# Finding the first edge of every 128 nodes by search, counting degrees by matmul, and reading x once in a graph network kernel

**Profile.** One profiled execution on the slowest core, in us unless ns is written; L12 is line 12 of the kernel. 1 busy time (PEld: TensorE's weight loads), 2 busy tenths in 40 slices (PEclk: granted clock), 3 DMA queues, 4 the chain that ended last, 5 costly groups with the idle time before them and its releaser, 6 DMA issues.

```text
span 5555.1 us, 73213 instructions
## 1 busy us (share of the span) xinstructions
PE 3685.1 (66%) x20059; PEld 2145.5 (39%) x20059; DVE 3823.6 (69%) x3882; ACT 1145.9 (21%) x1912; POOL 2347.5 (42%) x2400
## 2 busy tenths in 40 slices
PE   0000004888896676776775488876999999947777
PEld 0000002545454344444453355542333333336666
DVE  3433363777766277777677477776999999957776
ACT  0111001222222132322232111121111111113333
POOL 2777506544420733333300776606666666500000
PEclk9999999777756788888886566568999999979999
DMA  7321296767663554454441577742222222158886
GB/s 127 67 53 33 41 298 137 191 175 183 177 171 114 120 150 126 137 150 127 132 144 63 147 210 213 210 152 70 64 54 64 54 63 63 43 135 212 213 204 170
DMA packets 1358302, 730.29 MB, mean 131 GB/s; under 512 B 1267945, under 2 KB 1272288, under 8 KB 1357844
## 3 DMA queue, kind: packets, MB, share of 16 engines
q1 hardware_dynamic: 1088884, 612.41, 40.7%
q0 software_dynamic: 75664, 71.40, 6.3%
q10 hardware_dynamic: 193536, 44.13, 4.0%
HBM read 456.40 MB, written 279.74 MB: 133 GB/s over the span
## 4 chain that ended last, share of the span: by engine, by line
PE 33%; DVE 26%; issue 15%; POOL 9%; DMA 5%; SPq 4%; ACT 3%; ACTq 3%; DVEq 1%; POOLq 0%
DVE C L2313 8%; PE PS L1171 8%; POOL degree_d L861 7%; PE PS L1168 6%; PE PS L1184 3%; PE PS L1187 3%; DVE X L2142 3%; DMA messages_d<-GR 3%; POOL GR L869 2%; PE PS L1370 2%; PE PS L1207 2%; ACTq L1575 2%; DVE PS L2151 2%; DVE H L1839 2%; DVE A L2167 2%
## 5 line engine op out<-in xcount | busy, mean ns | idle before, releaser
L869 POOL DMA_INDIRECT GR<-h_odd,ix x1176 | 1139.7, 969 | 1261.2 <-issue 697.2
L869 POOL DMA_INDIRECT GR<-h_even,ix x784 | 786.7, 1003 | 971.5 <-DVEq L2102 734.7
L2313 DVE SCALAR_TENSOR_TENSOR C<-X,relcol,PS 128x896 f32<-128x896 f32 x896 | 962.2, 1140 | 61.7 <-PE PS L1370 29.7
L1370 PE MATMUL PS<-C,WR 128*64 128x512 f32 x3584 | 860.9, 606 | 18.1 <-DVE C L2313 16.1
L2112 DVE TENSOR_TENSOR A<-PS,local 128x512 f32<-128x512 f32 x784 | 520.8, 688 | 245.0 <-PE PS L1171 119.0
L1519 ACT ACTIVATE TT<-PS 128x512 f32<-128x512 f32 x448 | 243.7, 544 | 1252.6 <-PE PS L1171 1042.0
L861 POOL DMA_INDIRECT degree_d<-GR,wx x392 | 400.4, 1022 | 200.3 <-issue 119.2
L1827 DVE TENSOR_REDUCE st<-H 128x14 f32<-128x896 f32 x280 | 290.7, 1080 | 274.4 <-ACT H L1407 268.0
L1171 PE MATMUL PS<-A 128*64 128x128 f32 x3136 | 365.3, 348 | 161.9 <-DMA A<-messages_d 84.7
L1370 PEld LDWEIGHTS PS<-C,WR 128*64 128x64 f32 x3584 | 213.5, 136 | 539.3 <-DVE C L2313 392.2
L1171 PE MATMUL PS<-A,WIN 128*64 128x128 f32 x3136 | 372.3, 354 | 68.3 <-DVE A L2112 56.3
(11 more groups left out here) (253 smaller groups left out, 5542.1 us busy)
## 6 DMA issues: line engine op xcount, KB each, us to landing
x_stream<-X SPq DMA_DIRECT2D x84, 896.0 KB, 3.8
X<-x_stream SPq DMA_DIRECT2D x84, 896.0 KB
X<-in_x SPq DMA_DIRECT2D x81, 896.0 KB
h_even<-H SPq DMA_DIRECT2D x56, 896.0 KB, 6.5
messages_d<-GR SPq DMA_DIRECT2D x112, 448.0 KB
h_odd<-H SPq DMA_DIRECT2D x56, 896.0 KB, 5.7
H<-h_odd SPq DMA_DIRECT2D x56, 896.0 KB
A<-messages_d SPq DMA_DIRECT2D x896, 32.0 KB
```

Source lines behind the costliest of these rows:

```text
L869: pool.indirect_dma_start(G[s][:, j * D:(j + 1) * D], None, SOURCE[phase], bass.IndirectOffsetOnAxis(ap=ix[s][:, j:j + 1], axis=0)).then_i ...
L1370: ins = nc.tensor.matmul(to[half * D:(half + 1) * D, :], weights, mask[:, lo:lo + SPLIT], start=r == 0, stop=r == RP - 1 + side)
L2313: v.scalar_tensor_tensor(out=to, in0=kinds, scalar=relcol[:, r:r + 1], in1=(TPS, TPD)[side][:, 0:CW], op0=ALU.is_equal, op1=ALU.mult).then ...
```

**Old kernel.**

| | before |
|---|---|
| median of 3 runs | 5555.94 us |
| profiled execution | 5556.8 us, span 5555.1 us |
| mean granted TensorE clock | 0.842 |
| busy: PE / DVE / ACT / POOL | 66% / 69% / 21% / 42% |

**Reference program.**

```python
edge_index = jnp.stack([src, dst])
h = jnp.maximum(_layernorm(x, axis=-1), 0.0)
x = x + _L0_gnn_ref(h, L0_gnn_W, L0_gnn_b, edge_index)
...
def gcn_conv(x, W, b, edge_index, n_nodes):
    h = x @ W
    ...
    deg = jax.ops.segment_sum(jnp.ones(s.shape, dtype=h.dtype), d, num_segments=n_nodes)
    deg_inv_sqrt = jnp.where(deg > 0, deg ** (-0.5), 0.0)
    norm = deg_inv_sqrt[s] * deg_inv_sqrt[d]
    msgs = h[s] * norm[:, None]
    out = jax.ops.segment_sum(msgs, d, num_segments=n_nodes)
```

**Patch.** The phase "stats0" is gone: norm0 computes sum, squares, deviation and scaled rows from one read of x. The window starts no longer come from degrees: the first destination of each of 128 parts of the edges is compared with the window's number, the part found is gathered (7 indirect DMAs of 392 numbers a row) and compared again. Window destinations are gathered before the degrees exist. In the branch that `even` selects, degrees are now counted: for each window of 128 nodes VectorE makes the 128x128 zero-one matrix (four at a time, 128x512), and TensorE multiplies it with one column of ones (784 products of one column). The scatters stay in the other branch.

```diff
-PHASES = [("degree", 7), ("stats0", 7), ("norm0", 7), ("edge0", 7), ("node0", 7), ("edge1", 7), ("node1", 7),
+PHASES = [("degree", 7), ("norm0", 7), ("edge0", 7), ("node0", 7), ("edge1", 7), ("node1", 7),
...
-        dst_w = dram("dst_by_start", [EPAD // START, P], i32)
+        dst_w = dram("dst_by_start", [EPAD // START, ROW], i32)
+        dst_p = dram("dst_by_part", [P, EF], i32)
...
-        FEED = {"stats0": [(X, x)], "norm0": [(X, x)], "node0": [(X, x), (A, agg), (H, h_even)],
+        FEED = {"norm0": [(X, x)], "node0": [(X, x), (A, agg), (H, h_even)],
...
+                table(dst_w, bass.AP(tensor=dst_from.tensor, offset=dst_from.offset + FRONT, ap=[[START, EPAD // START], [1, ROW]]), tables_in)
+                table(dst_p, dst_from[FRONT:FRONT + EPAD].rearrange("(p i) -> p i", i=EF), tables_in)
...
-            def load_for_stats(k, s, i):
-                if i is None or i >= SLOTS:
-
-                    sp.wait_ge(centered.sem, centered.value("stats0", k - 1, 2 * (s + 1)))
-                load_rows(X, x, "stats0", k, s, i)
-
-            rotate(sp, [(load_for_stats, 0, 0)])
-
-
-            scatters_landed("degree")
-            sp.dma_start(rdeg[:, :].rearrange("p (b i) -> p b i", i=NI),
-                         deg_d.rearrange("(b p i) o -> p b (i o)", p=P, i=NI)).then_inc(flat_in, 16)
+            def degrees_from_scatters():
+                scatters_landed("degree")
+                sp.dma_start(rdeg[:, :].rearrange("p (b i) -> p b i", i=NI),
+                             deg_d.rearrange("(b p i) o -> p b (i o)", p=P, i=NI)).then_inc(degrees_in, 16)
+
+            sp.wait_ge(even_in, 1)
+            layer(sp, lambda: sp.sem_inc(passed, 1), degrees_from_scatters)
...
-            rotate(pool, [(scatter("degree", 1, deg_d), 0, 0)])
+            pool.wait_ge(parts_known, 1)
+            for t in range(7):
+                pool.indirect_dma_start(part_rows[:, t * EF:(t + 1) * EF].bitcast(i32), None, dst_p,
+                                        bass.IndirectOffsetOnAxis(ap=part_i[0:WT, t:t + 1], axis=0)).then_inc(part_rows_in, 16)
+            pool.wait_ge(starts_ready, 1)
+            for t in range(7):
+                pool.indirect_dma_start(window_dstf[:, t * ROW:(t + 1) * ROW].bitcast(i32), None, dst_w,
+                                        bass.IndirectOffsetOnAxis(ap=row_of[0:WT, t:t + 1], axis=0)).then_inc(window_dst_in, 16)
+            pool.wait_ge(even_in, 1)
+            layer(pool, lambda: pool.sem_inc(passed, 1), lambda: rotate(pool, [(scatter("degree", 1, deg_d), 0, 0)]))
...
+
+            pe.wait_ge(search_in, 1)
+            nc.tensor.matmul(OP[3][:, 0:P], ones[:, :], first_diag, start=True, stop=True).then_inc(search_out, 1)
...
+            pe.wait_ge(search_in, 2)
+            nc.tensor.matmul(OP[2][:, 0:4 * WT], ones[0:WT, :], starts_diag[:, 0:4 * WT], start=True, stop=True)
+            nc.tensor.matmul(OP[3][:, 0:3 * WT], ones[0:WT, :], starts_diag[:, 4 * WT:], start=True, stop=True).then_inc(search_out, 1)
             flat_turns(2)
-
-            pe.wait_ge(counts_in, 1)
-            for a in range(2):
-                ins = nc.tensor.matmul(OP[a][:, 0:WINDOWS // 2], ones[:, :], rdeg[:, a * (WINDOWS // 2):(a + 1) * (WINDOWS // 2)],
-                                       start=True, stop=True)
-            ins.then_inc(counts_out, 1)
-            pe.wait_ge(counts_in, 2)
+            pe.wait_ge(search_in, 3)
+            nc.tensor.matmul(MP[1][:, 0:7], ones[0:WT, :], fits_f[0:WT, :], start=True, stop=True).then_inc(search_out, 1)
             for t in range(7):
                 at = t % 4 * WT
-                ins = nc.tensor.transpose(OP[t // 4][:, at:at + WT], window_dstf[:, t * P:(t + 1) * P], ident[0:WT, 0:WT])
-            ins.then_inc(counts_out, 1)
+                ins = nc.tensor.transpose(OP[t // 4][:, at:at + WT], window_dstf[:, t * ROW:t * ROW + P], ident[0:WT, 0:WT])
+            ins.then_inc(search_out, 1)
             pe.wait_ge(even_in, 1)
+
+            def counts(k, s, i):
+                if i is None or i >= SLOTS:
+                    pe.wait_ge(counts_taken.sem, counts_taken.value("degree", k, s - 3))
+                for g in range(GROUPS):
+                    pe.wait_ge(onehot_ready.sem, onehot_ready.value("degree", k, GROUPS * s + g + 1))
+                    for t in range(GW4):
+                        at = g * GW4 + t
+                        ins = nc.tensor.matmul(COUNTS[s][:, at:at + 1], ONEHOT[ONCE[g]][:, t * P:(t + 1) * P], ones[:, 0:1], start=True, stop=True)
+                    ins.then_inc(onehot_used.sem, 1)
+
+            layer(pe, lambda: rotate(pe, [(counts, 0, 0)]), lambda: pe.sem_inc(passed, 1))
...
+            step(v.tensor_scalar(first_i, ew[:, 0:1].bitcast(i32), 7, None, ALU.arith_shift_right))
+            step(v.tensor_copy(first_w, first_i))
+            step(v.tensor_scalar(first_diag, ident[:, :], first_w, None, ALU.mult))
+            dve.sem_inc(search_in, 1)
+            dve.wait_ge(search_out, 1)
+            step(v.tensor_tensor(below, OP[3][:, 0:P].unsqueeze(1).broadcast_to([P, 7, P]), window_no.unsqueeze(2).broadcast_to([P, 7, P]),
+                                 ALU.is_lt))
+            step(v.tensor_reduce(part_f, below, AX.X, ALU.add))
+            step(v.tensor_scalar(part_f, part_f, -1.0, 0.0, ALU.add, ALU.max))
+            step(v.tensor_copy(part_i, part_f))
+            dve.sem_inc(parts_known, 1)
...
+            dve.wait_ge(part_rows_in, 16 * 7)
+            in_part = part_rows.rearrange("p (t e) -> p t e", e=EF)
+            step(v.tensor_copy(part_rows, part_rows.bitcast(i32)))
+            step(v.tensor_tensor(in_part, in_part, window_at[0:WT, :].unsqueeze(2).broadcast_to([WT, 7, EF]), ALU.is_lt))
+            step(v.tensor_reduce(start_f[0:WT, :], in_part, AX.X, ALU.add))
+            step(v.scalar_tensor_tensor(out=start_f[0:WT, :], in0=part_f[0:WT, :], scalar=float(EF), in1=start_f[0:WT, :],
+                                        op0=ALU.mult, op1=ALU.add))
+            step(v.tensor_scalar(start_f[0:WT, :], start_f[0:WT, :], float(E), 1.0 / START, ALU.min, ALU.mult))
+            step(v.tensor_copy(row_of[0:WT, :], start_f[0:WT, :]))
+            step(v.tensor_copy(whole_f[0:WT, :], row_of[0:WT, :]))
+            step(v.tensor_tensor(over_f[0:WT, :], whole_f[0:WT, :], start_f[0:WT, :], ALU.is_gt))
+            step(v.tensor_tensor(whole_f[0:WT, :], whole_f[0:WT, :], over_f[0:WT, :], ALU.subtract))
+            step(v.tensor_copy(row_of[0:WT, :], whole_f[0:WT, :]))
+            dve.sem_inc(starts_ready, 1)
+            step(v.tensor_tensor(starts_diag.rearrange("p (t w) -> p t w", w=WT), ident[0:WT, 0:WT].unsqueeze(1).broadcast_to([WT, 7, WT]),
+                                 whole_f[0:WT, :].unsqueeze(2).broadcast_to([WT, 7, WT]), ALU.mult))
+            dve.sem_inc(search_in, 1)
+
+            step(v.tensor_copy(lead_f, lead))
+            for a in range(1, WT // NI):
+                step(v.tensor_scalar(later, lane, float(a * NI), float(GE), ALU.is_ge, ALU.mult))
+                step(v.tensor_scalar(lead_f, lead_f, later, None, ALU.add))
+            step(v.scalar_tensor_tensor(out=lead_f[0:WT, :], in0=whole_f[0:WT, :], scalar=-float(START), in1=lead_f[0:WT, :],
+                                        op0=ALU.mult, op1=ALU.add))
+            step(v.tensor_scalar(lead_f, lead_f, 0.0, None, ALU.is_ge))
+            step(v.tensor_scalar(window_end, window_end, float(N), None, ALU.min))
+            dve.wait_ge(search_out, 2)
+            step(v.tensor_scalar(starts[:, 0:4 * WT], OP[2][96:97, 0:4 * WT], float(START), None, ALU.mult))
+            step(v.tensor_scalar(starts[:, 4 * WT:], OP[3][96:97, 0:3 * WT], float(START), None, ALU.mult))
+            step(v.tensor_copy(first_at, starts))
...
-            def stats_center(k, s, i):
-                block_ready("stats0", k, s, i)
-                center(X[s], s, nodes(sums_t, k * 4 + s))
-
-            def stats_variance(k, s, i):
-                variance("stats0", k, s, s + 1)
-
-            def stats_rstd(k, s, i):
-                dve.wait_ge(std_ready.sem, std_ready.value("stats0", k, s + 1))
-                step(v.reciprocal(nodes(rstd_t, k * 4 + s), spread_of(s, 1)))
-
-            dve.wait_ge(flat_in, 32)
-            rotate(dve, [(degree, 0, 2), (stats_variance, 1, VARIANCE_STEPS), (stats_center, 0, CENTER_STEPS),
-                         (stats_rstd, 1, 1)], step)
-            dve.wait_ge(flat_in, 48)
-            dve.sem_inc(counts_in, 1)
-            dve.wait_ge(counts_out, 1)
-            half = WINDOWS // 2
-            step(v.tensor_tensor_scan(ends[:, 0:half], f3[:, :], OP[0][:, 0:half], 0.0, ALU.mult, ALU.add))
-            step(v.tensor_tensor_scan(ends[:, half:], f3[:, :], OP[1][:, 0:half], ends[:, half - 1:half], ALU.mult, ALU.add))
-            step(v.tensor_scalar(ends[:, PADDED:], ends[:, PADDED:], -float(EPAD - E), None, ALU.add))
-            step.also(v.memset(starts[:, 0:1], 0.0))
```

(146 more changed lines are left out.)

**Effect.** Change in run time: -0.84%.

The changed kernel takes 5521.24 us, the median of 16 runs (5500.35 to 5574.78), against 5572.57 us of the kernel before in 16 runs (5548.56 to 5613.58). The ratio is 0.9916, 95% interval 0.9891 to 0.9941: faster by 0.8%, clear of the noise but less than 1%, where 5349 us had been forecast. The profiled execution took 5518.85 us, its span 5517.2 us.

What follows compares the result with a forecast made beforehand. The chain of degree scatters was taken to bound the kernel up to norm0's end at 847.1 us. After: 150 + 215 + 12 (degree factors) + 263 = 640 us, 207 us less, so 5349 us, range 5270 to 5430.

Steps and rivals of the forecast that it cites:

- norm0: After counting, before layer 0: four VectorE passes of 2.03 us plus 1.2 us make 9.4 us a block, 263 us.
- the counting: Degree work after preparation: TensorE is the limit, 1568 loads of 128 columns at 0.137 us an instruction, 215 us.
- Preparation: Before counting: 18 us move behind the weights, search levels add near 20, flag and window destinations 6; ready at about 150 us.
- Direction: Whole kernel: faster by over 1% 0.95, within 1% 0.03, slower by over 1% 0.02.
- the way to slower: In counting: load and one-column product do not overlap, 0.4 us an instruction, 627 us, kernel about 5761 us; slower by over 1% 0.02.

**Why the prediction was wrong.**

**The main cause.** The changed kernel counts degrees by 784 float32 products of one column on TensorE, and this counting takes 364 us instead of the forecast 215. Each product is two instructions, each loads 128 float32 columns, and each takes 0.216 us at the clock level that it got, the lower of two: 338.9 us, and 25 us of handovers. With only 64 of the 128 columns loaded, and half the result rows written, the instruction took 0.110 us, the counting 197 us and the whole kernel 5341 us. With the matrices in bfloat16 an instruction took 0.067 us, there were half as many, VectorE became the limit at 5.3 us a block, and the kernel took 5315 us, a ratio of 0.953 (0.945 to 0.962) where the change as given has 0.992 (0.989 to 0.994). So the loads of float32 matrices kept some 200 us of the gain.

**The clock under these loads.** The views print a granted clock of 1.00 for the counting, but the trace has no record of the clock before 822.0 us (before 938.0 us in the kernel before), and a stretch without a record is printed as 1.00. The length of a load tells the level. First two groups of the kernel before, at 960 to 984 us with a recorded clock of 0.50 and at 940 to 957 us with 1.00 (count, busy us, mean ns); then the loads of the counting, and those of the kernel before for products with two moving columns, at 3818.8 to 4870.0 us with a clock of 1.00 (ns of one: least, median, most); last, eight of these in a row (start us, us):

```profile
L1168 PEld LDWEIGHTS PS<-ident,H 128*128 128x128 f32 x18 | 4.5, 313 | 4.5 <-issue 2.6 <-DVE A L2112 1.8
L1168 PEld LDWEIGHTS PS<-ident,H 128*128 128x128 f32 x24 | 3.6, 188 | 2.3 <-issue 2.2
...
L1064 PEld LDWEIGHTS PS<-ones,A x1568: 286/333/338, 148.2 to 510.7; 128*128 128x128 f32 x196
...
L1354 PEld LDWEIGHTS PS<-halves,HT x448: 185/192/193, 3818.8 to 4870.0; 128*128 128x128 f32 x150
...
3818.79 0.97 PEld L1354 LDWEIGHTS PS<-halves,HT 128*128 128x128 f32 x8 [0.81 <-issue]
```

A float32 load of 128x128 for a product lasts 285 to 339 ns at 0.50 and 185 to 193 ns at 1.00, and all 1568 loads of the counting last 286 to 338 ns. So the counting ran at the lower level (1.2 GHz) from its start to its end, although TensorE was busy for 93 of every 100 us. The level is most of the excess: within a run of them the loads of the counting start 0.213 us apart, the eight at 1.00 start (0.97 - 0.19) / 7 = 0.111 us apart. An estimate from these numbers for a clock of 1.00, with 0.25 us for the last product (254 ns on average in that group of the kernel before) and the 0.91 us of handover once a block, is 28 x (55 x 0.111 + 0.25 + 0.91) = 203 us of counting, and a kernel near 5360 us. No run raised the clock in the counting, so this stays an estimate, and why the clock stayed low stays open.

**The step that failed.** The prediction took TensorE as the limit of the counting, which was right, and priced an instruction at 0.137 us where it took 0.216. It had the price from one load of 128 columns that took 0.18 us and one of a single column at 0.08 us. Both of these were transposes, and they are cheaper than products at either level: the kernel before has float32 loads of 128x128 for transposes with a median of 229 ns at 0.50 and 141 ns at 1.00, where those of products have 333 and 192 ns. That its 0.137 us lies near what such a product costs at 1.00 (59.0 us of TensorE over the 448 instructions with two moving columns, 0.132 us each) is luck: no clock level entered it. A float32 product of the kernel before also stood in its trace, at the lower level by the length of its loads (289 to 338 ns); they are, from the timeline of TensorE's loads between 640 and 682 us:

```profile
645.77 0.50 PEld L1032 LDWEIGHTS PS<-rdeg,ones 128*128 128x128 f32 x2 [542.91 <-DVEq L1872]
```

That is 0.25 us a load. At that price the counting would have been 392 us, and the forecast 5526 us; measured were 364 and 5521. That 5526 comes so close is luck as well: the counting was 28 us shorter, and norm0 and what follows it longer than in that sum. The prediction's other assumption, that a part of a load vanishes when loads follow each other, held: a load of the counting lasts 0.332 us on average and the next begins 0.213 us after it did.

The Trainium skill, "TensorE: Matmul & The Clock Gate", section "LDWEIGHTS (loading the stationary operand)", has the time of a load grow with its columns alone, as columns / 1.2 in ns, which is an estimate of 107 ns for 128 columns. The proportion agrees with the runs (0.110 and 0.216 us for 64 and 128 columns). The size is near the 0.111 us from load to load at a granted clock of 1.00, and half of what the counting took at the lower level, where the measurement decides. The same page of the Trainium skill, section "Weight-path perf modes — Fast Weight Load (FWL) and DoubleRow" says that the fast load needs 128 weights and a type other than float32; the fall from 0.216 to 0.067 us with bfloat16 agrees with it, though no run here separates that mode from the type.

**Preparation: right.** 150 us were forecast until flag and windows are ready, with 18 us for table arithmetic that the first product of the search for the window starts pushes behind the arrival of the last weight; it was 147.4 us. VectorE's timeline of the kernel after shows the wait, and the arithmetic after it:

```profile
65.19 0.29 DVE L1755 TENSOR_SCALAR H<-ident,H 128x128 f32<-128x128 f32 x1
91.58 1.09 DVE L1758 TENSOR_TENSOR C<-PS,A 128x896 f32<-128x896 f32 x1 [26.10 <-PE PS L1023]
...
94.35 0.36 DVE L1785 CAST GB<-dst_t 128x392 f32<-128x392 int32 x1
...
112.09 0.69 DVE L1783 SCALAR_TENSOR_TENSOR A<-A 98x512 f32<-98x512 f32 x1
```

VectorE waits 26.10 us with work at hand, and the arithmetic that filled 63.6 to 81.7 us before now fills 94.4 to 112.8 us.

**norm0: right, a little short.** The forecast was 9.4 us a block and 263 us; it was 274 us, of which a block is 9.5 us and the rest the filling of the loop. The kernel before had 166 us there, bound by the transfer of x, and made the statistics under a chain of scatters that was longer anyway. With the statistics put back under the counting, and x read twice, norm0 took 167 us, and the counting 456 instead of 364, so that the kernel took 5499 us (5482 to 5503), 22 us less than the change as given. The single read of x therefore frees transfers that were no limit afterwards and lengthens the path by VectorE's passes.

**Where the gain went, in one sum.** From the two traces: scatters of 522 us became a counting of 364 (158 less), the stretch between them and norm0 went from 40.6 to 14.6 us (26 less), the preparation grew by 28.7, and norm0 by 108: 47 us less at the end of norm0. What follows norm0 took 9 us longer, so the two profiled spans differ by 38 us; the medians differ by 51. Against the forecast of 640 us, norm0 ended 160 us late: 149 from the counting, 11 from norm0, and under 3 each from the other two stretches, with opposite signs.

**Direction and the way to slower: partly right.** Faster was right, but the gain of 0.8% lies within the 1% that had been given a chance of 0.03, where faster by over 1% had 0.95. The way to slower was a load and its product that do not overlap, at 0.4 us an instruction. That is not what happened: load and product last 0.332 and 0.352 us, overlap, and come 0.216 us apart. A dearer load alone took most of the gain. The range from 5270 to 5430 us ended at 0.189 us an instruction ((215 + 81) / 1568), hardly above the 0.18 us of a load that was taken for the worst case.

**What to carry to other kernels.**

A product with one moving column is priced by its stationary load. Take that price from a product of the same type, number of columns and kind in the trace (a transpose is another kind, and a float32 product has two loads), at the clock level that the new stretch will have, and multiply by the number of instructions. Where the trace has no record of the clock, a printed 1.00 says nothing; the length of a load of known shape does. If the matrix holds only zeros and ones, bfloat16 keeps the counts exact and took this counting off TensorE's limit. And work that is removed from under a longer chain gives nothing back: the same statistics cost 108 us once they stood on the path, and 92 us when they were put under the counting, which was shorter than the scatters and itself waits for VectorE's matrices.

**What was not expected of the hardware.**

A float32 instruction with 128 columns takes 0.216 us in the counting, with 64 columns 0.110 us; a bfloat16 instruction with 128 columns takes 0.067 us. The float32 ones ran at the lower clock level throughout, by the lengths of their loads (286 to 338 ns for 128 columns; 178 to 232 ns for 64, which last 177 to 233 ns at a recorded 0.50 and 132 to 138 ns at 1.00 in the kernel before). 364 us of nearly unbroken one-column products did not raise the clock. No bfloat16 load of this shape stands in a stretch with a recorded level, so the level of that run's counting isn't known.

The clock at the start of layer 0 differs. The stretches (us, busy time of PE, PEld, DVE, ACT, POOL, then clock, DMA share, GB/s), first of the kernel before, then of the one after:

```profile
878.00:948.00 70.00, 35.08 (x164) 21.27 (x164) 10.45 (x16) 4.97 (x8) 52.94 (x56) 1.00 0.80 162
...
928.00:938.00 10.00, 10.00 (x40) 5.95 (x38) 0.00 (x0) 0.60 (x1) 7.57 (x8) 1.00 0.86 156
938.00:948.00 10.00, 9.62 (x66) 5.98 (x65) 5.31 (x6) 2.87 (x4) 7.56 (x8) 1.00 1.19 257
```

```profile
831.00:901.00 70.00, 35.31 (x133) 21.09 (x134) 8.63 (x14) 2.79 (x6) 52.92 (x57) 0.50 0.79 162
...
901.00:911.00 10.00, 10.00 (x39) 5.17 (x39) 4.68 (x6) 4.12 (x5) 7.56 (x9) 0.50 0.26 52
911.00:921.00 10.00, 9.55 (x55) 6.49 (x56) 9.16 (x8) 1.07 (x4) 7.87 (x8) 0.84 0.23 48
```

Here too the 1.00 that is printed for the kernel before up to 938.0 us has no record behind it: its product loads of 128 columns last 287 to 339 ns there. Its clock rose at 938.0 us, 90 us after layer 0 began (40 instructions in the ten microseconds before, 66 in the ten after), that of the changed kernel at 914.2 us, 113 us after. In the same 70 us TensorE so got through 133 instructions instead of 164. The five profiled runs fall into two groups by this: where the clock rose after 90 us, what follows norm0 took 4707 us (kernel before) and 4705 us (half columns, bfloat16); where it rose after 113 us, 4716 us (changed kernel) and 4713 us (statistics put back). So some 8 us go with it, less than runs of one kernel differ by, and what sets the delay stays open.
